# Residual blocks of x in the four quarters of the down result's buffer, in a fused two-layer block on one core

**Profiler page.** The page is one execution under the profiler, slowest core; times in us unless marked ns, Lnnn a source line. Parts: engine busy times, 40 slices in busy tenths (PEclk is TensorE's granted clock), DMA queues, the critical chain, the costliest instruction groups (busy, mean ns, idle before and its releaser), DMA issues.

```text
span 1346.0 us, 22137 instructions
## 1 busy us (share of the span) xinstructions
PE 1310.5 (97%) x6897; PEld 1117.0 (83%) x6897; DVE 742.5 (55%) x1426; ACT 563.5 (42%) x1048; POOL 233.0 (17%) x256
## 2 busy tenths in 40 slices
PE   6999999999989999999999999999999999999898
PEld 5788888888878888888878888888888888888776
DVE  4556445664456444665456445664456544553775
ACT  3454434553354434553355434543354434442211
POOL 4022111221121211231121311231121111210000
PEclk9999999999999999999999999999999999999999
DMA  4564344533454344533454344533454334530785
GB/s 147 169 196 130 92 119 134 164 96 105 120 151 137 90 123 132 152 114 99 120 156 136 97 124 129 154 107 101 119 165 122 91 108 118 156 120 12 254 260 204
DMA packets 131117, 179.14 MB, mean 133 GB/s; under 512 B 50541, under 2 KB 67566, under 8 KB 128814
## 3 DMA queue, kind: packets, MB, share of 16 engines
q1 hardware_dynamic: 120238, 149.81, 37.1%
q0 software_dynamic: 10752, 27.80, 7.1%
HBM read 152.38 MB, written 25.17 MB: 132 GB/s over the span
## 4 chain that ended last, share of the span: by engine, by line
PE 83%; DVE 5%; DMA 4%; issue 3%; SPq 2%; ACT 2%; POOL 0%; DVEq 0%; ACTq 0%; POOLq 0%
PE bank L1150 26%; PE bank L1151 26%; PE bank L1152 26%; DMA res<-x_cols 1%; DVE da_lo L862 1%; DMA ag_raw<-d_scratch 1%; PE bank L1167 1%; PE bank L1231 1%; ACT da_hi L701 1%; PE bank L1168 1%; DMA out_cols<-w_raw 1%; SPq L448 1%; SPq L447 1%; DVE s L1121 1%; DVE x_lo L862 1%
## 5 line engine op out<-in xcount | busy, mean ns | idle before, releaser
L633 POOL DMA_INDIRECT b_raw<-b_gu,lora_now x176 | 171.6, 975 | 945.3 <-DVE bup_lo L862 883.7
L1150 PE MATMUL bank<-x_hi,wgate_hi 128*128 128x512 f32 x352 | 140.1, 398 | 6.1 <-issue 6.1
L1150 PE MATMUL bank<-act_hi,wdown_hi 128*128 128x512 f32 x352 | 141.6, 402 | 0.0
L1150 PE MATMUL bank<-x_hi,wup_hi 128*128 128x512 f32 x352 | 138.6, 394 | 0.0
L1151 PE MATMUL bank<-x_lo,wgate_hi 128*128 128x512 f32 x352 | 137.8, 392 | 0.0
L1151 PE MATMUL bank<-x_lo,wup_hi 128*128 128x512 f32 x352 | 137.8, 392 | 0.0
L1151 PE MATMUL bank<-act_lo,wdown_hi 128*128 128x512 f32 x352 | 137.6, 391 | 0.0
L1152 PE MATMUL bank<-x_hi,wgate_lo 128*128 128x512 f32 x352 | 137.6, 391 | 0.0
L1152 PE MATMUL bank<-act_hi,wdown_lo 128*128 128x512 f32 x352 | 137.3, 390 | 0.0
L1152 PE MATMUL bank<-x_hi,wup_lo 128*128 128x512 f32 x352 | 137.1, 389 | 0.0
L862 DVE TENSOR_TENSOR wgate_lo<-w_raw,wgate_hi 128x512 fp32r<-128x512 f32 x88 | 60.9, 692 | 128.9 <-ACT wgate_hi L701 128.9
(11 more groups left out here) (236 smaller groups left out, 3178.3 us busy)
## 6 DMA issues: line engine op xcount, KB each, us to landing
w_raw<-w SPq DMA_DIRECT2D x264, 256.0 KB, 2.8
x_raw<-x_rows SPq DMA_DIRECT2D x32, 256.0 KB, 2.7
ag_raw<-a_gu SPq DMA_DIRECT2D x128, 64.0 KB
d_scratch<-d_raw SPq DMA_DIRECT2D x8, 1024.0 KB, 5.7
res<-x_cols SPq DMA_DIRECT2D x30, 256.0 KB, 3.3
x_scratch<-res SPq DMA_DIRECT2D x30, 256.0 KB, 2.1
ad_raw<-a_dn SPq DMA_DIRECT2D x128, 48.0 KB, 1.8
w_raw<-x_scratch SPq DMA_DIRECT2D x24, 256.0 KB, 3.5
```

Source lines behind the costliest of these rows:

```text
L633: nc.gpsimd.indirect_dma_start(b_raw[:, a, w, :], None, b_gu, bass.IndirectOffsetOnAxis(lora_now[:, rows.par, w:w + 1], 0), element_offset ...
L1150: nc.tensor.matmul(out, w[0], x[0], start=first, stop=False, skip_group_check=True)
```

**Starting point.**

- time, median of 3: 1342.82 us (1341.04 to 1349.95)
- span of the profiled execution: 1346.0 us
- TensorE matmuls busy: 1310.5 us (97%)
- VectorE busy: 742.5 us (55%)
- ScalarE busy: 563.5 us (42%)
- GpSimd busy: 233.0 us (17%)
- granted TensorE clock: 9 (of 9) in all 40 slices
- DMA, share of 16 engines: 37.1% on the queue of SyncE
- loads of residual blocks into `res`: 30 of 256 KB, 3.3 us to landing

**Computes.**

```python
# x: [128 samples, 32 tokens, 512]; float32 throughout
def L0_cond(x, subjects, weights):           # a 32x32 mix of the tokens, chosen per sample
    return jnp.einsum('bct,bcd->bdt', x, weights[subjects])

def L0_ffn(x, ...):                          # dense base + 8 experts of rank 16, softmax router
    base_out = jnp.einsum('btd,od->bto', x, base_W) + base_b
    ...
    return base_out + lora

def L1_cond(x, ...):                         # gated FFN, 1376 wide, rank-16 adapters per sample
    gate = lora_add(jnp.einsum('bnh,fh->bnf', x, W_gate), x, A_gate, B_gate)
    up = lora_add(jnp.einsum('bnh,fh->bnf', x, W_up), x, A_up, B_up)
    act = jax.nn.silu(gate) * up
    return lora_add(jnp.einsum('bnf,hf->bnh', act, W_down), act, A_down, B_down)

def L1_ffn(input, ...):                      # dense layer, masked by clusters hit by any token
    ...

x = x + L0_ffn(L0_cond(x, subjects, weights), ...)     # called x1 below
x = x + L1_ffn(L1_cond(x, ...), ...)
```

**Modification.** The buffer `res` goes. All four residual blocks of a tile lie in the four quarters of `d_raw`. For the first tile they are loaded together ahead of its front, as two of them were before; for every later tile they are loaded in chunk 7 of the tile before, when the low part of the down adapter's rows has been made, instead of at steps `base` and `lora`. Each block has a semaphore of its own. The copies of `final` into `d_raw` wait until the next tile's four blocks are stored.

```diff
--- before.py
+++ after.py
@@ -226,7 +226,6 @@
         mix = sb("mix", [P, SPB, SEQ])
         mix_parts = sb("mix_parts", [P, 2 * P], F32R)
         xc_hi, xc_lo = pair("xc", [P, KD, N])
-        res = sb("res", [P, 2, N])
         x1_hi, x1_lo = zip(*[pair(f"x1_{q}", [P, KD, N]) for q in range(2)])
         s = sb("s", [P, 2, N])
         act_hi, act_lo = pair("act", [P, N])
@@ -302,7 +301,7 @@
         in_ag, in_bd = sem("in_ag"), sem("in_bd")
         in_x = [sem(f"in_x{a}") for a in range(2)]
         in_mix = [sem(f"in_mix{a}") for a in range(2)]
-        in_res = [sem(f"in_res{a}") for a in range(2)]
+        in_res = [sem(f"in_res{m}") for m in range(KD)]
         out_x1 = [sem(f"out_x1{a}") for a in range(2)]
         out_d = sem("out_d")
         in_mix_first = sem("in_mix_first")
@@ -392,14 +391,6 @@
         def mix_part(t, j):
             return hw_hi[:, 0:2 * P] if t.first() and j % 2 else mix_parts[:]
 
-        def res_place(t, m):
-
-            return d_raw[:, m, :] if t.first() and m >= 2 else res[:, m % 2, :]
-
-        def res_loads(t, m):
-
-            return 2 if t.first() else t.count(2, m // 2 + 1)
-
         def xc_place(x, h):
 
             b, k = h // 2, h % 2 * KH
@@ -438,7 +429,7 @@
                     .then_inc(in_x[j % 2], 16)
 
             def load_res(t, m):
-                sp.dma_start(res_place(t, m), x_cols_t[m, :, tokens(t)]).then_inc(in_res[m % 2], 16)
+                sp.dma_start(d_raw[:, m, :], x_cols_t[m, :, tokens(t)]).then_inc(in_res[m], 16)
 
             def load_adapters(t, table, dst, first, last, done, samples=range(SPT)):
 
@@ -483,19 +474,12 @@
                     if step == "base":
                         sp.wait_ge(spare_free, t.count(SPARE, USE[step, j] + 1))
                         sp.dma_start(x1_dram[bass.ds(t.index(), 1), j].rearrange("o p n -> p (o n)"),
-                                     res_place(t, j)).then_inc(out_x1[j % 2], 16)
-
-                    if step == "base" and j > 0 and not (j < 3 and t.first()) and (j < 3 or t.next().exists()):
-                        sp.wait_ge(out_x1[(j - 1) % 2], 16 * t.count(2, (j - 1) // 2 + 1))
-                        sp.wait_ge(lo["x1"], t.count(KD, j))
-                        if j < 3:
-                            load_res(t, j + 1)
-                        else:
-                            load_res(t.next(), 0)
-                    if step == "lora" and j == 0 and t.next().exists():
-                        sp.wait_ge(out_x1[1], 16 * t.count(2, 2))
-                        sp.wait_ge(lo["x1"], t.count(KD, KD))
-                        load_res(t.next(), 1)
+                                     d_raw[:, j, :]).then_inc(out_x1[j % 2], 16)
+
+                    if step == "up" and j == 7 and t.next().exists():
+                        sp.wait_ge(lo["bd"], t.count(1, 1))
+                        for m in range(KD):
+                            load_res(t.next(), m)
                     if step == "prep_ffn":
                         sp.wait_ge(lo["ffn"], 1)
                         sp.dma_start(d_in[0], d_dram[0]).then_inc(in_d[0], 16)
@@ -527,11 +511,9 @@
             load_adapters(t0, a_gu, ag_raw, 0, 2 * KD, in_ag, range(0, SPT // 2))
             serve([("prep_x", 2, t0), ("prep_x", 3, t0)])
             load_adapters(t0, a_gu, ag_raw, 0, 2 * KD, in_ag, range(SPT // 2, SPT))
-            load_res(t0, 0)
-            load_res(t0, 1)
             sp.wait_ge(lo["d"], 1)
-            load_res(t0, 2)
-            load_res(t0, 3)
+            for m in range(KD):
+                load_res(t0, m)
             for c in range(2):
                 for q in range(3):
                     load_w(t0, c, q, None)
@@ -774,7 +756,7 @@
                         copy(hw_hi[:], hw[:]).then_inc(hi["hw"], 1)
                     elif step == "base":
                         act.wait_ge(spare_free, t.count(SPARE, USE[step, j] + 1))
-                        copy(x1_hi[t.par][:, j, :], res_place(t, j)).then_inc(hi["x1"], 1)
+                        copy(x1_hi[t.par][:, j, :], d_raw[:, j, :]).then_inc(hi["x1"], 1)
                     elif step == "lora":
                         act.wait_ge(spare_free, t.count(SPARE, USE[step, j] + 1))
                         wait(act, pe[("gate", "up")[j]], t.count(FC, 0))
@@ -802,6 +784,9 @@
                     elif step == "final":
                         act.wait_ge(pe["final"], t.count(1, 1))
                         act.wait_ge(lo["bd"], t.count(1, 1))
+                        if t.next().exists():
+                            for q in range(2):
+                                act.wait_ge(out_x1[q], 16 * t.next().count(2, 2))
                         for m in range(0, KD, 2):
                             last = copy(d_raw[:, m, :], p_d[m][:])
                         last.then_inc(d_act, 1)
@@ -1013,8 +998,8 @@
                         minus(hw_lo[:], hw[:], hw_hi[:]).then_inc(lo["hw"], 1)
                     elif step == "base":
                         dve.wait_ge(pe["base"], t.count(KD, j + 1))
-                        dve.wait_ge(in_res[j % 2], 16 * res_loads(t, j))
-                        r = res_place(t, j)
+                        dve.wait_ge(in_res[j], 16 * t.count(1, 1))
+                        r = d_raw[:, j, :]
                         nc.vector.scalar_tensor_tensor(r, front_bank(t, step, j)[:], bias0[:, j:j + 1], r,
                                                        ALU.add, ALU.add)\
                             .then_inc(spare_free, 1)
@@ -1022,7 +1007,7 @@
                         split = range(max(j - 1, 0), j + (j == KD - 1)) if t.first() else (j,)
                         for m in split:
                             dve.wait_ge(hi["x1"], t.count(KD, m + 1))
-                            minus(x1_lo[t.par][:, m, :], res_place(t, m), x1_hi[t.par][:, m, :]).then_inc(lo["x1"], 1)
+                            minus(x1_lo[t.par][:, m, :], d_raw[:, m, :], x1_hi[t.par][:, m, :]).then_inc(lo["x1"], 1)
                     elif step == "lora":
                         dve.wait_ge(pe["lora"], t.count(2, j + 1))
                         masked(ranks[:, j, :], front_bank(t, step, j))\
@@ -1054,6 +1039,9 @@
                             rest_w(t, j + 1, DOWN)
                     elif step == "final":
                         dve.wait_ge(pe["final"], t.count(1, 1))
+                        if t.next().exists():
+                            for q in range(2):
+                                dve.wait_ge(out_x1[q], 16 * t.next().count(2, 2))
                         for m in range(1, KD, 2):
                             last = nc.vector.tensor_copy(d_raw[:, m, :], p_d[m][:])
                         last.then_inc(d_dve, 1)
```

**Forecast.** The prediction took TensorE to bound the kernel, busy for 1310.5 of 1346.0 us. From 1342.8 us it subtracted 2.5 us of TensorE stops, forecasting 1340.3 us, range 1336.5 to 1344.0.

**Effect.** Change in run time: -0.45%.

The kernel after takes 1338.08 us (median of 10 runs, 1335.13 to 1339.26), the kernel before in the same comparison 1344.34 us (10 runs, 1340.61 to 1349.95). The ratio is 0.9955 with a 95% interval of 0.9939 to 0.9971: 6.0 us less, between 3.9 and 8.2.

What follows compares the result with a forecast made beforehand.

Steps and rivals of the forecast that it cites:

- TensorE sets the end, and only its stops count: Whole kernel: TensorE busy 1310.5 of 1346.0 us at full clock, so only its standstills for x blocks can be gained.
- The early load lets the sum follow its bank: Block 3, loaded in chunk 7: VectorE adds it near 185 us; rounding and low part finish before up chunk ends near 188.2.
- The size of the sum: Next tile's gate-and-up adapter product: 0.72 + 0.26 = 0.98 us removed here; between 2.1 and 4.5 us over all tiles.
- 6.9 us of matmul waits: All matmul waits for the block's sum and low part, 5.2 + 1.7 us, including the first tile's, which stay.
- The reason for the late load: Before, block 3 is asked for only when block 1's place has been stored and rounded, at 184.55 us.
- The burst of four loads: Chunk 7: four loads in a row cost the queue about 1.4 us of issue, with weights two chunks ahead.
- The strongest way to slower: The 1 MB burst delays a weight chunk by 1 us in each of 7 tiles, giving about 1350 us.
- the new waits ahead of the final copies: Before the final copies: the new waits for the x1 stores end about 30 us earlier.

**Why the prediction was right in its way and small in its size.**

The main cause of the 6.0 us (3.9 to 8.2) is the load of residual block 3. It came so late in six of the eight tiles that TensorE stood at the first adapter product of the next tile, twice in each: for the block's sum and then for its low part. With this one load made late again in the kernel after, the gain was gone (ratio to before 1.0002, 0.9988 to 1.0017); with this one load made early in the kernel before, it was there in full (0.9954, 0.9937 to 0.9971). The change itself had 0.9955 (0.9939 to 0.9971).

Where the time lies is read by setting the starts of the weight loads of the two traces beside each other (6,897 in each, in the same order) and noting where their distance changes. At the first adapter product of tiles 2 to 8 it changes by:

| tile | at the sum, us | at the low part, us |
|---|---|---|
| 2 | 0.79 | 0.34 |
| 3 | 0.36 | 0.33 |
| 4 | 0.61 | 0.33 |
| 5 | 0.55 | 0.33 |
| 6 | 0.58 | 0.32 |
| 7 | 0.53 | 0.33 |
| 8 | 0 | 0.13 |

Together 5.5 us, which agrees with the timed 6.0. At the same fourteen places the kernel before with block 3 alone made early agrees with the kernel after to 0.01 us at each, and the kernel after with block 3 late again lies 6.2 us behind it in all.

The other 7 us between the two profiled spans are not put down to the change: 1.3 us by the end of the first tile's front, some 3.7 us around the two turns of the loop, and 2.0 us behind the last tile. The kernel with block 3 late again, which timed as the kernel before, differs from it in its trace by 1.6, 1.1 and 1.3 us at the same places, and the kernel before with four adapter loads moved behind the load of block 3 on SyncE, which timed as the kernel after, differs from that one by 2.4 us around the loop turns. So these places differ by microseconds between kernels whose times agree. Each kernel has one trace, so how much one kernel varies there from run to run is not shown.

Point by point:

- **TensorE sets the end, and only its stops count: right for this change.** The prediction refused the 28.2 us that VectorE waited for these loads and the 20 us or so that they held in the chain of waits. The chain went through the load because it looks back from the last release; TensorE was working on the up chunk for all but the last part of it.
- **The early load lets the sum follow its bank: right.** VectorE's idle time before the sum fell from 4.35 us, for the load, to 1.25 us, for the bank, and the low part was ready 0.97 us ahead of its use.
- **The size of the sum: wrong, and this is the step that failed.** The prediction had 0.72 + 0.26 = 0.98 us for one tile from the weight loads, close to the 1.13 us measured there; six such tiles would have been 5.9. But it said that between 2.1 and 4.5 us would go and took 2.5, near the lower end: the 2.1 us for which TensorE's matmuls were idle in seven windows of 32 us. The matmul records overlap. These are the last two ahead of the stop of tile 2 and the first behind it, in the kernel before:

```profile
188.00 0.28 PE L1151 MATMUL bank<-rankup_lo,bup_hi 128*128 128x256 f32 x1
188.12 0.28 PE L1152 MATMUL bank<-rankup_hi,bup_lo 128*128 128x256 f32 x1
188.91 0.38 PE L1150 MATMUL bank<-x_hi,da_hi 128*128 128x256 f32 x1 [0.51 <-DVE res L1018]
```

  They last 0.28 us and start every 0.12 us, so the modelled end of the last one covers the first 0.28 us of a stop of 0.79 us. The Trainium skill, page "Perfetto Trace Analysis", section "Tensor Engine Instruction (MATMUL, LD_WEIGHTS)", says that the profiler reports an end for TensorE that is computed from the instruction's size and a delay, and not observed; records of 0.28 us that start every 0.12 us agree. At the second stop 0.06 us of 0.34 were left. Twelve times 0.28 us is 3.4 us, and with the 2.1 us that makes the 5.5. The idle times of weight loads were the better reading; for the kernel before, 160 to 1130 us:

```profile
PEld bank L1150 <- DVE res L1018: 3.0, 6, 0.7
PEld bank L1150 <- DVE x_lo L862: 1.6, 6, 0.3
```

  That is 4.6 us. What was left was 0.07 us at each of the twelve, since the next load would have started 0.07 us before the last one ended (every 0.12 us, 0.19 us long); with the 0.13 us of tile 8 that makes 5.5 us. The upper bound of 4.5 us had no working. The 6.9 us of matmul waits named beside it were no bound for this place: of the 5.2 us put down to low parts, 1.6 us fall in the first tile and 3.6 us behind the last one, and only the 1.7 us put down to the sum lie here.
- **The time, inside the range in part by luck.** 1338.08 us lies within 1336.5 to 1344.0 us, which is wider than the 2.1 to 4.5 us that the prediction summed. The gain of 6.0 us lies above those; of its interval, 3.9 to 8.2 us, only the lowest part reaches below 4.5. And the forecast started from 1342.8 us, where the kernel before in the comparison measured 1344.34, so that 1.5 us of the 3.5 us missing in the gain were made up by the start.
- **The reason for the late load: only half right.** The prediction said that block 3 was asked for late because block 1's place had to be stored and split first. That was true of the program and not of the time. On SyncE four adapter loads, 4.22 us of issue, stood between the sum of block 2 and its store, and the load of block 3 came behind that store. With two places kept, and these four loads put behind the load of block 3, the kernel took 1336.9 us, ratio 0.9960 (0.9945 to 0.9974), the gain of the change within the intervals. More room was one way to step out of the queue's order, not what the kernel lacked.
- **The burst of four loads: right that it is harmless.** It held SyncE for 1.90 us, not 1.4, and a block landed in 4.7 us instead of 3.3 (2.9 where block 3 alone was loaded early); the weight loads still landed in 2.8 us. The strongest way to slower, one microsecond of weight delay in each tile, did not occur. Nor do the new waits ahead of the final copies show: in the first tile these copies begin at 216.5 us, and the last block's store had left at 184.60.

With a second load of block 3 put ahead of the real one, the kernel took 27.0 us more (23.2 to 30.6). The place was exposed in full: nothing downstream took up the added delay. There each stop grew by 2.9 us, and the aligned starts add up to 31.2 us at the seven places, of which 19.0 us are idle time of the weight loads (23.3 + 0.3, less 3.0 + 1.6). The other 12 us are TensorE at a lower clock, which the starts show as 0.21 us from one weight load to the next in place of 0.12. That profiled execution spent 3.3 us less at the two loop turns and 1.9 us less ahead of the first of these places and behind the last, so its span grew by less, 25.9 us.

**What to carry to other kernels.**

Price a stop of the limiting engine by the starts of its instructions, aligned between two traces or against their even spacing, and not by busy time in a window: here 2.1 us of modelled idle time stood for 5.5. Where stops of some microseconds are added, look at the granted clock behind them too: with the load doubled it brought 12 us beside 19 us of stops. A wait of another engine, or a share of the chain, says that a load is late, not what it costs. When a load is late, look first at what stands ahead of it on the queue that issues it: moving four loads behind it did what a buffer of four places did.

**What the runs showed of the hardware.**

- A stop of TensorE can cost more than its length, by the clock behind it. Behind a stop of 3.65 us, with the load of block 3 doubled, the granted clock was 1.00 at first, with weight loads every 0.12 us, and from about 0.8 us after the restart they started every 0.21 us; the granted clock was 0.59 in a window of 4 us there, and 0.50, the level of 1.2 GHz, in the 6 us around and behind the restart after a stop of 3.60 us in the next tile. In the 4 us behind each of the seven stops of that kernel, 2.73 to 3.65 us long, it was between 0.50 and 0.65. In this kernel that cost some 12 us beside 19 us of added stop. The Trainium skill, page "TensorE: Matmul & The Clock Gate", section "What's actually happening", has two levels, 1.2 and 2.4 GHz, set by how busy TensorE was of late; the traces agree with the two levels.
- The length of the one stop before it did not settle whether the clock fell. Behind the stops of 0.72 and 0.26 us in the kernel before, the granted clock of 189 to 193 us was 1.00, and it fell at none of the twelve. But among the products behind the last tile there is a place where TensorE stops for 1.67 us in every kernel here; in the 4 us behind it the clock stayed in the kernel before (1.00, the first row) and fell in the kernel after (0.57, the second):

```profile
1264.07:1268.07 4.00, 4.00 (x20) 3.40 (x21) 3.93 (x7) 0.58 (x1) 0.00 (x0) 1.00 0.33 125
```

```profile
1253.48:1257.48 4.00, 3.99 (x11) 3.15 (x12) 3.93 (x7) 0.00 (x0) 0.00 (x0) 0.57 0.33 124
```

  The fall cost the kernel after 1.6 us there. With block 3 alone early, with the adapter loads moved and with the load doubled the clock fell at this stop too, and with block 3 late again it did not. In the other direction, behind a stop of 2.82 us at a turn of the loop, in the kernel with the load doubled, the granted clock of the next 4 us was 1.00. What decides it was not tested.
- The kernel before had such a dip without any change to it: a stop of 3.22 us between weight loads at a turn of the loop (2.79 us between matmul records), put down to "issue", and then, in the window behind it,

```profile
391.00:395.00 4.00, 3.94 (x14) 3.38 (x15) 1.18 (x3) 1.66 (x4) 0.00 (x0) 0.60 0.41 106
```

  In the kernel after, the stop at that turn was 1.84 us (1.40 between matmul records) and the clock stayed at 1.00. Of the 3.7 us that the profiled executions differ by around the loop turns, 3.5 lie at this one: 1.9 us of stops and 1.6 us of clock. What makes such a stop long or short was not tested. The page's row of the clock, with 9 in all 40 slices, does not show these dips: a slice is 34 us long.
